# Repeated turns of the identity matrix by TensorE at the ends of the phases and of the layer stack

## The diff under test

`keep_turning(out, count)` issues `count` turns (a 128 by 128 float32 transpose) of the identity matrix into a PSUM bank that nobody holds at that time. The result is read by nobody. Counts are fixed in tables: `KEEP_FIRST` for units of the stack's first sample, `KEEP_LAST` for units of its last, `X_KEEP[first]` for the first sample of the first (True) and second (False) attention, `F_KEEP` for the last phase; `"end"` stands behind the last unit of a phase. The turns stand ahead of the waits of the unit that is named. The sums of the counts are 92 and 118 in the stack, 120 and 73 in the attentions, 22 in the last phase, 425 in all.

```diff
+KEEP_FIRST = {("qk", 0): 14, ("tr", 0): 22, ("tr", 1): 5, ("qk", 4): 12, ("tr", 2): 20, ("qk", 5): 12, ("qk", 6): 7}
+KEEP_LAST = {("xnt", 0): 56, ("gate", 0): 22, ("up", 2): 22, ("w2", 0): 6, "end": 12}
+X_KEEP = {True: {("qk", 0): 30, ("st", 0): 48, "end": 42}, False: {("zt", 0): 22, ("qk", 0): 9, ("st", 0): 32, "end": 10}}
+F_KEEP = 22
...
+        def keep_turning(out, count):
+            for _ in range(count):
+                pe.transpose(out[:, 0:P], ident[:], ident[:])
+
         def dense(n, use, idx, lag):
             m = n - lag
             if not on(m):
                 return
+            if isinstance(m, int) and m == 0:
+                keep_turning(ps_o, KEEP_FIRST.get((use, idx), 0))
+            if isinstance(m, int) and m == STEPS - 1 and (use, idx) in KEEP_LAST:
+                pe.wait_ge(sim_masked, STEPS * PAIRS)
+                keep_turning(ps_sim[0], KEEP_LAST[use, idx])
...
         for n in EDGES[1]:
             step(n)
+        keep_turning(ps_sim[0], KEEP_LAST["end"])
...
             bank_ = mm_bank(use, idx)
+            if m == 0:
+                keep_turning(ps_sim[0], X_KEEP[first].get((use, idx), 0))
...
         for n in STEPS:
             step(n)
+        pe.wait_ge(exp_done, 2 * BATCH * XPAIRS)
+        keep_turning(ps_sim[0], X_KEEP[first]["end"])
...
             if on(n):
+                if isinstance(n, int) and n == 0:
+                    for _ in range(F_KEEP):
+                        pe.transpose(ps_down[:, 0:P], ident[:], ident[:])
                 pe.wait_ge(z_ready, n + 1)
```

## The computation

```python
x = x + _L0_xattn_ref(_layernorm(x), ctx_1024, ctx_1024, ...)   # cross attention, 16 heads of 16
x = x + _L0_ffn_ref(_layernorm(x), ...)                         # the stack: 6 layers, see below
x = x + _L1_xattn_ref(_layernorm(x), ctx_1024, ctx_1024, ...)   # cross attention again
x = x + _L1_ffn_ref(_layernorm(x), ...)                         # silu(x @ wg.T) * (x @ wu.T) @ wd.T

# the stack
for i in range(DEPTH):                                          # DEPTH = 6
    x = attn_layer(shift_tokens(x), Wqkv[i], ...) + x           # 16 heads of 64, windows of 64, rotary
    x = ffn_layer(shift_tokens(x), ...) + x                     # norm, 682 hidden, gelu gate
```

## Baseline

| | |
|---|---|
| time, median of 3 | 3354.72 us |
| the profiled execution: its time, its span | 3359.48 us, 3357.8 us |
| TensorE matmul busy | 3196.1 us (95%) |
| VectorE busy | 2770.1 us (82%) |
| ScalarE busy | 2489.2 us (74%) |
| GpSimd busy | 2260.2 us (67%) |
| mean granted clock of TensorE | 0.98 |

### One profiled run, no edit

How to read it: one execution, slowest core, us unless ns; L and a number is a source line. 1 busy time by engine, 2 the same in 40 slices (tenths; PEclk the granted TensorE clock), 3 DMA queues, 4 the chain that set the end, 5 groups by cost and what they waited for, 6 DMA issues and landing times. The chain is left out here.

```text
span 3357.8 us, 93821 instructions
## 1 busy us (share of the span) xinstructions
PE 3196.1 (95%) x29824; PEld 2729.2 (81%) x29824; DVE 2770.1 (82%) x9030; ACT 2489.2 (74%) x6927; POOL 2260.2 (67%) x2042
## 2 busy tenths in 40 slices
PE   7997999999999999999999999999999999879989
PEld 5775788888888888888888888888888888757769
DVE  6995788888888888888888888888888888669954
ACT  6884777777777777777777777777777777558952
POOL 6775665598756887568876679855788566456630
PEclk8998999999999999999999999999999999879999
DMA  2210000011000110001110001100011000010000
GB/s 70 61 35 25 9 6 8 14 32 40 15 9 4 36 35 26 9 4 33 35 29 5 8 24 41 32 5 8 23 39 32 8 4 5 31 41 21 14 4 23
DMA packets 36875, 75.81 MB, mean 23 GB/s; under 512 B 6096, under 2 KB 14112, under 8 KB 36736
## 3 DMA queue, kind: packets, MB, share of 16 engines
q0 software_dynamic: 12448, 41.96, 4.4%
q1 hardware_dynamic: 24288, 32.22, 2.8%
HBM read 54.25 MB, written 4.19 MB: 17 GB/s over the span
## 5 line engine op out<-in xcount | busy, mean ns | idle before, releaser
L853 POOL TENSOR_TENSOR qk_tok<-qk_tok,rot_tmp 128x512 f32<-128x512 f32 x384 | 499.1, 1300 | 539.9 <-DVE rot_tmp L515 538.9
L687 ACT ACTIVATE probs<-probs,nbias,qsc 128x128 f32<-128x128 f32 x1536 | 741.3, 488 | 48.3 <-DVE nbias L468 46.4
L256 PE MATMUL ps_mm<-wh,xth 128*128 128x512 f32 x1152 | 487.2, 423 | 10.5 <-DVE rot_tmp L515 7.2
L846 POOL TENSOR_TENSOR probs<-probs,rinv 128x512 f32<-128x512 f32 x384 | 411.7, 1072 | 75.2 <-DVE rinv L452 75.2
L258 PE MATMUL ps_mm<-wh,xtl 128*128 128x512 f32 x1152 | 456.3, 396 | 0.0
L257 PE MATMUL ps_mm<-wl,xth 128*128 128x512 f32 x1152 | 455.1, 395 | 0.0
L462 DVE CUSTOM_DVE_ANT_0 probs<-ps_sim,mask 128x128 f32<-128x128 f32 x1536 | 353.5, 286 | 74.6 <-issue 62.7
L707 ACT ACTIVATE squares<-ps_mm 128x512 f32<-128x512 f32 x384 | 230.3, 600 | 230.3 <-PE ps_mm L258 192.5
L256 PE MATMUL ps_mm<-xnh,wh 128*124 128x256 f32 (+1 forms) x1056 | 307.5, 291 | 7.9 <-DVE hid L552 4.6
L257 PE MATMUL ps_mm<-xnl,wh 128*124 128x256 f32 (+1 forms) x1056 | 297.7, 282 | 0.0
L258 PE MATMUL ps_mm<-xnh,wl 128*124 128x256 f32 (+1 forms) x1056 | 297.5, 282 | 0.0
(11 more groups left out here) (260 smaller groups left out, 10158.0 us busy)
## 6 DMA issues: line engine op xcount, KB each, us to landing
raw<-in_stack_w POOLq DMA_DIRECT2D x98, 256.0 KB, 3.0
ycur<-y SPq DMA_DIRECT2D x48, 256.0 KB, 2.3
raw<-in_stack_w POOLq DMA_DIRECT2D x20, 248.0 KB, 3.0
a_raw<-in_stack_w POOLq DMA_DIRECT2D x16, 256.0 KB, 3.0
shifted<-y SPq DMA_DIRECT2D x48, 56.0 KB, 1.9
c_raw_int<-in_ffn_w POOLq DMA_DIRECT2D x9, 256.0 KB, 3.0
y<-in_x SPq DMA_DIRECT2D x8, 256.0 KB, 2.8
a_c_in_tile<-in_ctx SPq DMA_DIRECT2D x8, 256.0 KB, 3.0
```

The lines of the kernel that those rows point to most:

```text
L256: pe.matmul(out, lhs_h, rhs_h, start=start, stop=False, **kw)
L687: mm = sc.activation(probs[:, r % 2, c, :], probs[:, r % 2, c, :], ACT.Exp, bias=nbias[:, r, c:c + 1], scale=qsc[:, p, c:c + 1], accum_out ...
L846: gp.tensor_tensor(probs[:, r % 2], probs[:, r % 2], rinv[:, r, :].unsqueeze(2).broadcast_to([P, BLOCKS, P]), ALU.mult).then_inc(normed, 1)
L853: gp.tensor_tensor(qk_tok[:, which, t, :], qk_tok[:, which, t, :], rot_tmp[:], ALU.add).then_inc(qk_rotated, 1)
```

## A guess before measuring

No engine's throughput was taken to bound the touched ends, where phases fill or drain and TensorE and VectorE alternate. Of some 31 us available, a quarter lost, 24 us gained gave 3331 us, range 3314 to 3347 us.

## Timing with the edit

Run time stayed within half a per cent, down by 0.34%.

The changed kernel takes 3346.59 us (median of 7, 3340.50 to 3349.85); the kernel before took 3356.20 us in the same series (median of 7, 3352.44 to 3360.69). The ratio is 0.9966, with a 95% interval of 0.9956 to 0.9977: faster by 0.34%, which is 7.7 to 14.8 us. I had forecast 24 us.

What follows compares the result with a forecast made beforehand.

Steps and rivals of the forecast that it cites:

- Faster, by turns that run inside waits and hold the clock up: 425 added turns, 55 us, nearly all inside TensorE's existing waits, keep its clock up; faster by over 0.2% with chance 0.87.
- 31 us to be had, and a quarter of it lost: Slow stretches at touched ends: four give 10.6 us, others estimated at twice that; a quarter lost to VectorE, GpSimd or overruns.
- Turns outlast their waits and cost about 1 us: The 30 turns ahead of the first projection, at 0.24 us each while the clock is low, may run about 1 us over.
- The gain reaches the end: Nearly all of 24 us reaches the kernel's end, since phases follow one another and TensorE is always busy mid-stack.
- The other side: In the waits the clock stays low or falls again; turns take 102 us, overrun by some 25 us; slower: chance 0.05.

## Afterwards

### Why the prediction was wrong

**Faster, by turns that run inside waits and hold the clock up: right.** The kernel is 0.34% faster (0.23 to 0.44%). The main cause is the clock that TensorE keeps where TensorE and VectorE alone hand one sample to and fro: from the norm of the stack's last sample to the next phase, six kernels with turns there took 23.1 to 24.5 us, two without 28.3 and 28.6. In the last phase, from the first rows turned to the second, six took 10.6 to 10.7 us and two without 12.5 and 13.5. These two stages give 4.9 and 2.4 us, of 11.4 us found in all. The first attention's start gives 3.2 us more, with a wide spread, and 1.5 us of that are VectorE's rows, which are longer where they fall together with GpSimd's and are not shown to go by the turns. By whole kernels, the one with the turns of the stack's end alone was 0 to 6 us faster than the kernel before, the one with all turns but these 7 to 13 us.

**31 us to be had, and a quarter of it lost: wrong, and this is the step that failed.** The prediction took, for each slow stretch of the kernel before, TensorE's busy time times what the clock lacked, and took three quarters of the sum for gain. Worked out so by stage, the stretches hold 5.6 us in the first attention's start (20 to 40 us), 6.6 in the stack's start (300 to 340), 5.5 in the stack's end (2920 to 2960), 7.6 in the second attention's start (2960 to 2990) and 3.8 in the last phase (3230 to 3250), 29 us. The gains were 3.2, 0.4, 4.9, 0.5 and 2.4 us. So the loss was not a quarter but three fifths, and most of it sits in two places:

- The stack's start gave 0.4 of 6.6 us although the clock did rise, from 0.67 and 0.68 to 0.90 and 1.00. GpSimd paces it: it makes tables and splits weights until its first rotation, and TensorE's faster rows only wait longer for it. The first turned keys start 22.7 us after the first row before and 22.8 us after the change. With two of GpSimd's splits moved behind its first step they came after 21.6 us without the turns and 20.3 us with them, so the clock's worth of 1.3 us shows only then. The prediction had named GpSimd as a reason for loss and priced it by a share for all stages, not stage by stage.
- The attentions' starts gave 3.7 of 13.2 us. Behind the operand of the first turned heads, where 10.6 of the 13.2 us lay, the kernels with turns were 1.0 us shorter in the first attention and 0.1 in the second, for there the turns didn't hold the clock. The 48 turns of the first attention stop 2.3 us short of that operand; 8 heads later the clock fell, 12 turned heads took 2.91 us, and 30 to 40 us had 0.66 of the clock, as before. With 66 turns, up to the operand, the same 12 heads took 1.8 us, but so they did in one other trace with a gap of 1.87 us, so that the gap is a likely cause and not a shown one. In the second attention, with 56 turns and 0.63 us left open, the clock fell anyway a little later, among waits of 0.2 to 1.1 us (0.66 from 2970 to 2980 us). The prediction took it that turns in the first long wait carry over the thin work behind it. Ahead of the operand in the second attention the clock did rise and saved 1.24 us, but VectorE's last rows there then fell together with GpSimd's and took 2.4 to 2.6 instead of 1.6 us.

**Turns outlast their waits and cost about 1 us: hardly.** The 30 turns ahead of the first projection took 5.32 us in the changed kernel and ended 0.40 us before it started, so that they cost nothing in that trace. In the trace of the kernel with 66 turns in the next wait, where the weights came earlier, they held the projection up by some 0.8 us. In none of the five stages just named were the kernels with turns longer on average than those without.

**The gain reaches the end: right for the stack's end and what follows, wrong for the stack's start.** The differences of all stages and the 0.35 us ahead of the first one add up to the 9.6 us between the two spans, but the stack's long middle is 1.9 us longer in the changed kernel (2544.6 against 2542.7 us). From the stack's first row to its last norm three kernels without turns at its start took 2620.0 to 2622.2 us and three with them 2621.3 to 2622.7, so the 0.4 us gained at its start are not there at its end.

**The other side, that the clock doesn't rise and the turns overrun, 3380 us: did not occur.** The granted clock at the stack's end, from 2930 to 2940 us, went from 0.63 to 1.00.

What one trace can't tell: the two traces differ by 2.7 us between the last two norms of the stack (43.2 against 40.5 us), but a kernel without the turns at the stack's end has 40.5 us as well, so that isn't the change's. In the other direction the second attention's tail took 10.2 instead of 8.7 us in the trace after, and 8.7 us in the six other changed kernels. The first attention from the second sample's rows to the stack, whose code is the same in all but for the turns at its very end, took 260.7 to 269.4 us over eight traces, more of a spread than any stage's gain. Only the stages that hold over several kernels are put down to the turns.

### What to carry to other kernels

Turns that nobody reads are worth their place where TensorE's rows lie on the chain and its waits are long; before counting on them, look stage by stage whether another engine's next result, here GpSimd's, comes at the same time whatever TensorE does. Busy time at half clock is TensorE's time and an upper bound, not the chain's. Thin work behind a filler can drop the clock again, and a gap left open ahead of the operand may do so too. An earlier result can also push a row of VectorE on top of one of GpSimd, which makes both longer: the clock's 1.24 us in the second attention's start came down to 0.4 us so. A gain of a few us per stage needs several traces, since a stage with an unlucky clock differs by as much.

### What the runs showed of the hardware

VectorE's rows lengthen beside GpSimd's: a pair of splits that took 1.29 us away from them took 2.39 us where it ran from 18.07 us beside a split of GpSimd's from 18.25 us, and that one took 1.67 instead of 1.31 us.

The clock's fall is partly a matter of when a gap comes. Behind 48 turns and a gap of 1.87 us twelve turned heads took 1.8 us in one trace, at the full clock, and behind a gap of 1.88 us 2.84 us in another. The last output projection of the first attention follows a wait of 1.07 to 1.09 us in all eight traces; its first row, first in the changed kernel and then in the one with turns at the stack's end alone:

```profile
294.11 0.55 PE L1241 MATMUL a_ps_mm<-a_wo_h,wh 128*128 128x256 f32 x1 [1.07 <-DVE wl L1484]
```

```profile
294.44 0.36 PE L1241 MATMUL a_ps_mm<-a_wo_h,wh 128*128 128x256 f32 x1 [1.09 <-DVE wl L1484]
```

The first is at half clock, the second at the full one. Three of the eight traces have 0.36 us there and reach the stack 9.8 us later, five have 0.55 us and need 11.6 to 12.2 us, and it doesn't go by the turns. The second attention's tail, in the kernel before and in the changed one:

```profile
3231.28 0.36 PE L1227 MATMUL c_ps_mm<-wh,c_spare_h 128*128 128x256 f32 x1 [1.09 <-DVE c_spare_l L1462]
```

```profile
3223.30 0.46 PE L1241 MATMUL c_ps_mm<-wh,c_spare_h 128*128 128x256 f32 x1 [1.09 <-DVE c_spare_l L1484]
```

The Trainium skill, "TensorE: Matmul & The Clock Gate", section "What's actually happening", says that the monitor behind the clock runs freely and doesn't start anew with a kernel, so that the point of change moves from run to run. The traces agree as far as they go: the same wait of 1.09 us left the clock full in one and not in another. It also fits the spread of the changed kernel, whose fastest execution of 3340.50 us had a mean clock of 0.993 and whose slowest of 3349.85 us had 0.990. Under that rule no fixed count of turns suits every execution; that wasn't tried.
